# Block kernel (modulated attention and mixture-of-experts feed-forward): loads, turns and fills reordered at the start and at the last attention batch

**Trace summary.** The page is one execution under the profiler, slowest core; times in us unless marked ns, Lnnn a source line. Parts: engine busy times, 40 slices in busy tenths (PEclk is TensorE's granted clock), DMA queues, the critical chain, the costliest instruction groups (busy, mean ns, idle before and its releaser), DMA issues.

```text
span 491.8 us, 9113 instructions
## 1 busy us (share of the span) xinstructions
PE 454.7 (92%) x2987; PEld 311.1 (63%) x3017; DVE 344.3 (70%) x805; ACT 259.1 (53%) x489; POOL 352.3 (72%) x393
## 2 busy tenths in 40 slices
PE   4567599999999999999999889999999999999996
PEld 3534466677656776667766457666666666666673
DVE  4667668998989988899778657565656565655332
ACT  8351467677676777767776763333333333333231
POOL 4552757798777887778777988695959595958353
PEclk9998989999999999999999999999999999999999
DMA  7543832335332443233430040405050405050501
GB/s 212 158 130 100 194 95 82 104 102 167 107 120 65 135 127 95 92 106 91 125 108 24 5 172 1 173 1 192 3 194 2 193 2 194 1 193 1 195 1 43
DMA packets 37111, 50.45 MB, mean 103 GB/s; under 512 B 5192, under 2 KB 29800, under 8 KB 36040
## 3 DMA queue, kind: packets, MB, share of 16 engines
q1 hardware_dynamic: 35608, 47.37, 30.5%
q10 hardware_dynamic: 1456, 2.49, 1.6%
HBM read 38.30 MB, written 10.63 MB: 99 GB/s over the span
## 4 chain that ended last, share of the span: by engine, by line
PE 80%; DVE 6%; POOL 4%; DMA 3%; SPq 3%; issue 2%; ACT 1%; ACTq 0%; DVEq 0%; POOLq 0%
PE ps_b L1218 14%; PE ps_o L1129 9%; PE ps_s L1079 9%; PE ps_s L1038 8%; PE ps_s L1040 8%; PE ps_s L1039 8%; PE ps_s L1109 5%; PE ps_s L1077 4%; PE ps_s L1113 3%; DMA q_all<-qk_rows 2%; DVE xn L772 2%; DVE mx L857 1%; PE ps_t L1142 1%; PE ps_a L1173 1%; POOL ex L557 1%
## 5 line engine op out<-in xcount | busy, mean ns | idle before, releaser
L857 DVE TENSOR_REDUCE mx<-ps_s 128x2 f32<-128x512 f32 (+1 forms) x192 | 126.0, 684 | 35.7 <-PE ps_s L1079 34.3
L668 ACT ACTIVATE probs<-ps_s 128x512 f32<-128x512 f32 x192 | 108.6, 593 | 40.7 <-PE ps_s L1109 19.4
L576 POOL TENSOR_TENSOR v_ones<-v_ones,k_apart 128x512 f32<-128x512 f32 x64 | 84.5, 1324 | 46.4 <-DVE v_ones L993 45.7
L1079 PE MATMUL ps_s<-k_apart,q_all 96*128 96x512 f32 x192 | 100.8, 539 | 3.6 <-DVE mx L857 3.3
L534 POOL TENSOR_SCALAR_AFFINE_SELECT probs<-probs 128x512 f32<-128x512 f32 (+1 forms) x96 | 75.0, 794 | 40.0 <-ACT probs L668 39.3
L735 ACT ACTIVATE turned<-ps_s 128x512 f32<-128x512 f32 x80 | 47.8, 598 | 103.8 <-PE ps_s L1040 103.7
L993 DVE TENSOR_TENSOR v_ones<-turned,ps_s 128x512 f32<-128x512 f32 x80 | 54.7, 684 | 63.6 <-PE ps_s L1040 47.3
L1218 PE MATMUL ps_b<-v_ones,wd_sb 128*128 128x512 f32 x160 | 76.5, 592 | 0.0
L1077 PE MATMUL ps_s<-mask_q,ident_b 128*128 128x256 bf16 (+1 forms) x162 | 51.1, 315 | 12.7 <-DMA k_apart<-qk_rows 7.0
L1129 PE MATMUL ps_o<-probs,v_ones 128*32 128x128 f32 (+1 forms) x1024 | 58.4, 335 | 1.7 <-POOL probs L534 1.6
L487 POOL TENSOR_SCALAR q_late<-q_all,own 104x512 fp32r<-104x512 f32 x32 | 50.5, 1588 | 5.2 <-DMA q_all<-mT 5.2
(11 more groups left out here) (167 smaller groups left out, 830.1 us busy)
## 6 DMA issues: line engine op xcount, KB each, us to landing
k_apart<-comb_rows SPq DMA_DIRECT2D x8, 2048.0 KB, 8.0
qk_rows<-hilo SPq DMA_DIRECT2D x32, 256.0 KB, 2.3
k_apart<-qk_rows SPq DMA_DIRECT2D x188, 32.0 KB
q_all<-qk_rows SPq DMA_DIRECT2D x45, 128.0 KB, 2.9
k_late<-qk_rows SPq DMA_DIRECT2D x48, 64.0 KB, 2.0
out<-x_all SPq DMA_DIRECT2D x8, 256.0 KB, 2.3
wmod_sb<-in_wgu ACTq DMA_DIRECT2D x5, 256.0 KB, 3.3
q_all<-mT SPq DMA_DIRECT2D x64, 8.0 KB
```

What stands on the lines that cost most here:

```text
L576: g.tensor_tensor(h, h, w.rearrange("i (t e p) -> i e t p", t=T, e=E)[:, k - NSH], ALU.mult).then_inc(hid_weighed, 1)
L668: s.activation(probs[u][:, 512 * half:512 * half + 512], ps_s[2 + r % 2][:, :], ACT.Exp, scale=SCALE).then_inc(exp_done, 1)
L857: v.reduce_max(mx[:, 1 if heads == 2 else 0, NG * a + head:NG * a + head + heads], ps_s[r % 2][:, :].rearrange("p (g q) -> p g q", g=heads ...
L1079: mm(view[:, :, :], q_all[b % NQ][0:KS, a, P * t:P * t + P], k_apart[b % NQ][0:KS, a, head:head + heads, 0:keys], start=False, stop=True, ...
```

**Timings so far.**

- time, median of 3 runs: 495.23 us (495.07 to 495.51)
- profiled execution: 493.52 us, span 491.8 us
- TensorE matmul busy: 454.7 us (92%)
- VectorE, ScalarE, GpSimd busy: 344.3, 259.1, 352.3 us
- chain that ended last: TensorE 80%, VectorE 6%, GpSimd 4%, DMA 3%
- 40 to 45 us: matmul busy, granted clock: 2.17 of 5 us, 0.93
- 45 to 50 us: 4.78 of 5 us, 0.73
- 55 to 60 us: 1.47 of 5 us, 1.00
- 60 to 65 us: 3.43 of 5 us, 0.66
- 120 to 200 us: 77.50 of 80 us, 1.00
- 300 to 491 us: 187.38 of 191 us, 1.00

**Computes.**

```python
mod = (silu(c) @ wmod).reshape(16, 6, 1, -1)
sa, ca, ga, sb, cb, gb = (mod[:, n] for n in range(6))
ga, gb = (sign(g) * maximum(abs(g), 0.25) for g in (ga, gb))
h = layernorm(x) * (1 + ca) + sa
Q, K, V = rope(split(h @ Wq)), rope(split(h @ Wk)), split(h @ Wv)
scores = where(causal, Q @ K.T / sqrt(8), -inf)
x = x + ga * (merge(softmax(scores) @ V) @ Wo)
h = layernorm(x) * (1 + cb) + sb
y = sum_e comb[:, e] * ((silu(h @ wg[e].T) * (h @ wu[e].T)) @ wd[e].T)   # top 2 of 8, capacity
x = x + gb * (y + shared(h))
```

**Modification.** Nothing that is computed changes. In the tables: `m_turn` of a batch comes before `max.0` of the next batch instead of after it; `get_late` of a batch moves behind `get_q` and `get_k` of the next; `put_ones.1`, which fills the ones rows of the second key buffer, and `put_gates` come earlier, `put_ones.2` later, and `load_gates` moves from ahead of the third batch's `get_q` to behind the second batch's `get_k`; on ScalarE the clearing of key buffers 1 and 2 is swapped; on GpSimd `mask_rows` moves from just ahead of the second batch's `lo` to just behind the first batch's. `keep_busy` adds matmuls of 128x512 bf16 whose result nobody reads: 12 ahead of the first batch's first maximum round and 1 in each of its other eleven, 5 ahead of the second batch's first, and 6, 1, 1, 1 in the last four exponential rounds of the last batch.

```diff
--- before.py
+++ after.py
@@ -45,25 +45,25 @@
 ATTENTION_PERIOD, FEED_PERIOD = 16.0, 23.6
 ONCE = {
     "act": """
-        clear_v.0 -30.31, load_down 4.61, clear_k.2 10.83, clear_v.3 23.55, clear_v.2 25.89,
-        get_first 26.03, clear_v.1 28.87, clear_k.1 29.00, w_load.0 45.73, w_high.0 73.90, w_load.1 112.27,
+        clear_v.0 -30.31, load_down 4.61, clear_k.1 10.83, clear_v.3 23.55, clear_v.2 25.89,
+        get_first 26.03, clear_v.1 28.87, clear_k.2 29.00, w_load.0 45.73, w_high.0 73.90, w_load.1 112.27,
         w_high.1 116.32, w_load.2 122.83, w_high.2 128.44, w_load.3 135.50, w_high.3 143.45,
         w_load.4 165.34, w_high.4 185.69""",
     "dve": """
         gate_sizes 31.91""",
     "pool": """
-        feed_constants -11.02, own_rows 10.94, ones_v.0 14.67, ones_rows 18.17, ones_v.2 37.81,
-        mask_rows 39.99, ones_v.3 46.40, ones_v.1 46.94, clear_late 47.26, w_low.0 120.03, w_low.1 128.37,
+        feed_constants -11.02, own_rows 10.94, ones_v.0 14.67, ones_rows 18.17, mask_rows 26.26,
+        ones_v.2 37.81, ones_v.3 46.40, ones_v.1 46.94, clear_late 47.26, w_low.0 120.03, w_low.1 128.37,
         w_low.2 141.35, w_low.3 164.91, w_low.4 224.80""",
     "sp": """
-        put_ones.0 -106.23, put_ones.2 3.47, put_ones.1 19.14, put_gates 20.44, load_gates 32.51""",
+        put_ones.0 -106.23, put_ones.1 3.38, put_gates 3.43, load_gates 19.33, put_ones.2 19.43""",
 }
 
 ATTENTION = {
     "pe": """
         x_turn 0.00, qk.0 3.36, qk.1 6.24, v 10.03, max.0 28.13, max.1 28.38, max.2 29.00, max.3 30.13,
         max.4 31.21, max.5 32.49, max.6 32.90, max.7 35.12, max.8 35.95, max.9 36.82, max.10 40.52,
-        max.11 40.75, m_turn 44.18, exp.0 49.21, exp.1 49.85, exp.2 51.71, exp.3 52.61, exp.4 53.60,
+        max.11 40.75, m_turn 44.08, exp.0 49.21, exp.1 49.85, exp.2 51.71, exp.3 52.61, exp.4 53.60,
         exp.5 55.34, exp.6 57.25, exp.7 58.03, values.0 58.17, exp.8 59.69, exp.9 59.79, values.1 60.45,
         exp.10 61.11, values.2 62.38, exp.11 63.13, values.3 64.72, values.4 66.30, o_turn 70.12,
         on_turn 73.04, wo 74.13""",
@@ -80,7 +80,7 @@
         rstd 0.00, add 22.38, lo 26.16, late_pool.2 63.19, late_pool.3 63.51, mask.0 66.77, mask.1 69.53,
         mask.2 70.64, mask.3 72.62, mask.4 74.75, mask.5 75.20, x1 95.74""",
     "sp": """
-        put 0.00, get_q 0.74, get_k 3.23, get_late 8.93, m_put 25.10""",
+        put 0.00, get_q 0.74, get_k 3.23, get_late 20.93, m_put 25.10""",
 }
 
 FEED = {
@@ -1062,8 +1062,20 @@
                              start=True, stop=True)
                 ins.then_inc(v_ready, 1)
 
+            def keep_busy(bank, count):
+
+                for _ in range(count):
+                    mm(bank[:, :], ident_b[:, :], ident_b[:, :].unsqueeze(1).to_broadcast([P, NG, P]), start=True,
+                       stop=True)
+
             def max_scores_of(b, r):
                 a, head, heads = max_round(r)
+                if b == 0:
+                    if r == 0:
+                        pe.wait_ge(mod_stored, 2)
+                    keep_busy(ps_o, 1 if r else 12)
+                elif b == 1 and r == 0:
+                    keep_busy(ps_o, 5)
                 t = 1 if heads == 2 else 0
                 keys = S if t else P
                 if r == 0:
@@ -1092,6 +1104,10 @@
                 ins.then_inc(max_turned, 1)
 
             def exp_scores_of(b, r):
+                if b == B - 1 and r >= NG:
+                    if r == NG:
+                        pe.wait_ge(max_taken, NR * B)
+                    keep_busy(ps_s[1], 6 if r == 2 * NG else 1)
                 if r == 0:
                     pe.wait_ge(max_put, 16 * NA * (b + 1))
                     if b < NQ:
```

**Effect.** The kernel now needs 0.86% less time.

| | before | after |
|---|---|---|
| time, median | 495.15 us (494.63 to 495.51) | 490.69 us (488.81 to 492.04) |
| ratio, 95% interval | | 0.9914 (0.989 to 0.9938) |
| profiled execution, span | 493.52 us, 491.8 us | 488.81 us, 487.1 us |
| TensorE busy | 454.7 us | 458.2 us |
| 40 to 45, 45 to 50 us: granted clock | 0.93, 0.73 | 1.00, 1.00 |

The kernel is 4.5 us faster by the medians; the profiled spans differ by 4.7 us. The profiled execution after is the fastest of its four. The other three took 490.38, 491.00 and 492.04 us at a mean clock of 0.988, 0.984 and 0.990 against 0.998, and where those lost their clock no trace shows. The profiled execution before is a fast one too: 493.52 us, against 494.63 to 495.51 us for the kernel before run beside this one and 493.21 to 496.87 us in 19 executions beside the first four experiments.

A forecast was written before the change was run, and what follows sets the result against it. TensorE was taken as held by the q and k exchange at the start, then 97 to 98% busy. Gains 2.8 + 3.5 + 2 = 8.3 us, less 2.2 us for fillers, about -6 us: 489.0 us, range 485.5 to 492.5.

The forecast's parts named there:

- the clock they cost: At the start, TensorE's granted clock falls after each gap, costing about 3 us more; 2 us of it counted as won.
- the fillers in the last batch: Last batch, where the chain already runs on TensorE: nine fillers of 0.24 us each cost 2.2 us together.
- the steady stretch: After the start: expected unchanged, since the late keys have slack and the maxima are ready before their turn.
- the first stall: TensorE's idle time before the second batch's first maximum round: 2.83 us, should close, counted as 2.8 us won.
- The second stall: TensorE's idle time before the third batch's first maximum round, q behind the gates: 3.5 us of 5.10 counted as won.
- The fear that the first batch's maxima queue behind the gates: At the start: only 3.5 of 5.10 us won; at worst the stall only moves, 497 us; slower 0.06.
- The fillers as a whole: Fillers should lift the clock earlier at the start; the nine in the last batch cost 2.2 us.

The follow-up runs named there:

- the first four experiments: The kernel after with one thing undone each: all fillers out 487.3 us, last batch's fillers out 488.24, gates put back 493.55, late keys put back 493.98.

**Why the prediction was right.**

The prediction was 489.0 us against 495.2 before, range 485.5 to 492.5; measured were 490.69 us. Its argument was: two stalls of TensorE at the start, both caused mainly by what SyncE issues ahead of the loads of q and k, vanish (8.3 us with the clock they cost), the fillers in the last batch give 2.2 us back, and the steady stretch stays. The mechanism held. One term of the sum, the first stall, was counted far too high (2.8 us for 0.74), which the range of 3.5 us to either side took in; the last batch's fillers, at 1.7 us for 2.2, made good a part of it.

**The main cause is the order of SyncE's transfers at the start, and it takes both halves of it.** With only the load of the gates put back ahead of the third batch's q the kernel took 493.55 us, with only the late keys' load put back ahead of the next batch's operands 493.98 us, and with both moved 490.69 us, against 495.15 us before. So either one alone gives back 2.9 or 3.3 us by the medians. In the profiled executions it is 4.6 or 5.1 us, but there the kernel with both moved was 1.9 us faster than its median, and the other two ran at theirs. Each reopens one stall of over 3 us: in front of the third batch's first round 3.19 us, in front of the first batch's first exponential round 3.70 us. Behind the stall TensorE runs near half its clock (0.53 and 0.50 in 5 us, the lower of its two levels, 1.2 GHz, for nearly the whole stretch).

**The gates and q.** Put behind 1 MB of gates, the third batch's q took 8.95 us from its last issue before and 7.55 us with the gates put back; in the kernel after none of its three loads took more than 2.9 us. The Trainium skill, "DMA: Bandwidth & Descriptors", section "Queues, rings and completion order", says that SyncE owns one row of rings and that each DMA engine takes its descriptors in ring order; the trace agrees, with these numbers, but does not single it out. So what counted here is what was issued ahead of the load, not the size of the load that is waited for. Whether it is the order within SyncE's queue or the DMA engines being busy with the megabyte was not separated: no run issued the gates from another engine.

**The start was put at 8.3 us and measured 6.4.** The term that was mis-sized is the first gap. Closing it was counted as 2.8 us, but the second batch's first round moved by only 0.74 us (43.72 to 42.98). In the new order it stands behind the transpose of the first batch's maxima, which VectorE finishes only at 41.6 us (42.0 before), and then the five fillers take another 1.1 us. From there to the third batch's first round 4.70 us were won, and after it 1.00 us more by batch 15's transpose, where the clock before had been 0.66. Together 0.74 + 4.70 + 1.00 = 6.44 us. The second stall and the clock had been counted as 3.5 + 2 = 5.5 us, and 5.70 us came of them. The fault in reading was to take a gap of TensorE as the price of the wait named beside it; the next wait behind it, VectorE's, was not asked for. With the transpose put back behind the round, the round came at 41.52 us, 2.2 us earlier than before, and batch 1's transpose still at 55.59 us (55.65 after): an earlier first round alone bought nothing. VectorE is busy 4.75, 4.61 and 4.85 us of each 5 us from 45 to 60 us in the kernel after.

**What closed the first stall.** The prediction named three causes: a mask on GpSimd, the late keys' load ahead of the store, and a slow key load behind the clearing of its buffer (1.78 us; it is the second of the twelve and not the first). With the late keys' load put back alone the store started at 31.74 us, as before (31.81), and yet the second batch's first round came at 42.25 us without a stall, since its key loads were all issued by 39.35 us instead of 41.92. So the late keys' load was not needed for it; the order of the key buffer's clearing and its ones rows, perhaps with the mask, did it, and no run separates these. What the late keys' move buys is that the first batch's maxima leave SyncE 1.6 us earlier.

**The fear that the first batch's maxima queue behind the gates** was counted as 1.6 us. In the kernel after they land 3.02 us after their last issue and TensorE waits 0.66 us for them. With the gates ahead as well it was 2.00 us in the kernel with the transpose put back and 2.11 us in the one without fillers, so how much of the 3.02 us is the gates' stays open. With the late keys put back the maxima leave SyncE 1.6 us later and take 3.70 us, and the wait becomes 3.70 us: there is no room in this order, since TensorE already waits for them.

**The last batch's fillers** were forecast as nine of 0.24 us, 2.2 us. There are thirteen, but four stand where TensorE waits for GpSimd. The other nine stretch the way from the values to the first gate product from 3.58 to 5.26 us, 1.7 us. With the last batch's fillers left out the stretch and the span shrink by 1.7 us (488.24 us by the median).

**The fillers as a whole** were expected to help at the start ("lift the clock earlier") and to cost at the end. That they lift the clock is not shown: in 30 to 35 us it was 0.50 without any on the new order, 1.00 with them, but also 1.00 in the kernel before, which has none. The 0.50 cost little, since VectorE sets the pace there (first transpose at 41.86 us against 41.67). With no filler at all the kernel took 487.3 us, ratio 0.9852 (0.9827 to 0.9876) to the kernel before, against 0.9914 (0.989 to 0.9938) with them. The change would have been about 3 us better without its fillers: the rest of the change took 7.8 us off the 495.1 us of the kernel before. At the start it is the five ahead of the second batch's first round that cost: without fillers that round stood 0.23 us behind the first transpose instead of 1.31, and batch 1's transpose came 1.36 us earlier, of which 0.64 us were left at batch 15's. With the start's fillers alone on the old order the kernel took 493.76 us, 1.7 us below the kernel before, with nothing in the profiled spans to show for it but a mean clock of 0.988 against 0.979 over all executions.

**The steady stretch** stayed, as forecast. The lead over the kernel before is 6.78 us at batch 2's transpose and 6.44 us at batch 15's. With the transpose put back behind the next batch's first round the kernel took 490.38 us, the same. A lead won within the start is not always kept: that kernel was 0.93 us ahead at batch 2's transpose and 0.23 us at batch 15's.

What stays open is why three of the four executions after were 1.6 to 3.2 us slower than the profiled one, at a lower mean clock. All kernels with the new order and fewer fillers had medians 2.4 and 3.4 us lower, where their spans are lower by 1.7 and 2.2 us, so part of it may belong to the fillers. But the kernel before spreads as widely (493.21 to 496.87 us in 19 executions, mean clock 0.965 to 0.993), so the spread is not the change's alone; no trace of a slower execution was taken.

**What to carry to other kernels.**

Where one engine issues all transfers, list what stands ahead of each load that is waited for: a large load that nobody needs yet, or a load that waits for a buffer, costs whatever is behind it, and it can cost far from where it stands. Before counting a stall as won, ask which wait comes next behind it, here VectorE's maxima, done 1.7 us before the stall ended. Matmuls that are there only to hold the clock need a run without them before they are kept: here no profile shows one that paid, and where TensorE had no gap nine of them cost 1.7 us.

**What the runs showed of the hardware.**

The clock fell not only behind a long gap. Behind idle times of 2.38, 3.19 and 3.70 us it was 0.68, 0.53 and 0.50 in the 5 us that follow. But in the kernel without fillers it was also 0.66 in 270 to 275 us, where TensorE was busy 4.17 of the 5 us and no single idle time nearby was over 0.7 us; in the kernel without the last batch's fillers, which has the same instructions there, it was 1.00 (busy 3.39 us). At the start the kernel after and the one without the last batch's fillers run the same program, and in 25 to 30 us one had 1.00 and the other 0.62. So one trace with a clock of 1.00 does not say that a sparse stretch is safe.
